# Small sums of the variance on ScalarE, and another order of the last steps, in the last group of a two-layer graph-attention kernel

## The chip, the cores and the metric

The kernel runs on the 8 cores of one Trainium2 chip. Every core takes 16 of the 128 graphs and the cores exchange nothing. The metric is the device time of the slowest core, in microseconds (us). All times of instructions below are those of core 3 of one profiled execution, counted from the start of its span.

## The reference, cut to what matters

`x` is 128 graphs of 128 nodes with 384 features, `adj` the 0/1 adjacency of each graph. Two layers of graph attention follow one another, each behind a layer norm with a ReLU and added to its input:

```
h = max(layernorm(x), 0);  x = x + L0(h, adj)
h = max(layernorm(x), 0);  x = x + L1(h, adj)
```

The change is in the end of `L1`, which is, for one graph:

```
p     = softmax(h h^T / sqrt(384));  delta = p * adj
attn  = delta / (sum(delta) + 1e-10)
ctx   = triu(attn, above the diagonal) (h W_left^T + b_left)
      + diag(attn) * (h W_self^T + b_self)
      + tril(attn, below the diagonal) (h W_right^T + b_right)
out   = relu((ctx - mean(ctx)) / sqrt(var(ctx) + 1e-12) * gamma + beta)
```

The kernel does not divide by the sum. It leaves `ctx` scaled by it, and scales the 1e-12 instead: with `z` the sum of the exponentials and `s` the sum of the masked ones, `q0 = z * 1e-10 + s`, and the inverse deviation is `(var + q0 * q0 * 1e-12) ^ -0.5`. These are the small sums of the title: one number for each of the 128 nodes of a graph.

## The kernel before, in words

A core works on its 16 graphs in 4 groups of 4 (`G = 4`). The second layer is `l1_phase`. Products are made in three matmuls from high and low parts of both operands, so each value has a high part (a cast by ScalarE, "ACT") and a low part (value less high part, by VectorE, "DVE"). In the last group the order is written out by hand, graph by graph, in `last_iteration` of each engine's block. TensorE ("PE") makes, in the order of `value_order`, for graph i the values LEFT, RIGHT and SELF, and the context i (C0 to C3): L0 R0 S0, L1 R1 S1 C0, L2 R2 S2 C1, L3 R3 C2 S3 C3. They go to 4 PSUM banks in turn.

For graph i of the last group the steps are:
- `last_high` (ACT, L1412) and `last_low` (DVE, L1672): high and low part of a LEFT or RIGHT value, from PSUM. `own_out` (ACT, L1418): the SELF value out of PSUM.
- `context_out` (DVE, L1500): `c = own * diag + context`, frees the bank; column 384 of `c` holds `s`.
- `last_variance` (DVE): `q0` (L1626), the statistics of 384 columns (L1628), `q0 * q0 * 1e-12` (L1631), their aggregate (L1635), and the sum (L1639).
- `last_inverse` (GpSimd, "POOL", L1854): the power -0.5.
- `last_centre` (DVE, L1644): `(c - mean) * gamma`. `last_end` (DVE, L1659): `c * inverse + beta`. `last_residual` (DVE, L1665): `max(c, 0) + x` into the output tile.

Between them the group before is finished: `before_centre` (ACT, L1435), `before_affine` (POOL, L1860 times gamma and L1862 plus beta) and `before_residual` (DVE, L1651). Graph 2 and graph 3 of `before_residual` let SyncE ("SP") store 3 graphs and 1 graph of the group before. `diagonals` (ACT, L1429) sums the picked diagonals of two graphs.

An engine issues its instructions in order and waits at each semaphore in its own queue. So the order in each `last_iteration` is the order on the engine, and a waiting instruction holds all that stand behind it. SP's queue stores the output (`store_last`, L1227, and L1232, L1237); the store of the very last graph is issued by ACT (L1469).

Of the kernel before, what the change touches and what calls it, by code (L numbers as in the profile page):

```python
# [29 lines left out]
ALU = mybir.AluOpType  # L30
# [981 lines left out]
def l1_phase(nc, kept, x, x2, adj_t, out):  # L1012
# [11 lines left out]
    with ExitStack() as ctx:  # L1024
# [162 lines left out]
        @block.sync  # L1187
        def _(sp):
            def iteration(t):
                if t < groups - 2:  # L1190
                    if t >= 1:

                        wait_front(sp, t - 1)
                    sp.dma_start(xin[:], x_g[t + 1]).then_inc(x_loaded, 16)
                if t == 0:
                    sp.dma_start(adj_tr[:], adj_t_g[0]).then_inc(adj_loaded, 16)
                if t < groups - 1:

                    sp.wait_ge(masks_ready, t + 1)
                    sp.dma_start(adj_tr[:], adj_t_g[t + 1]).then_inc(adj_loaded, 16)  # L1200
                if t == 0:

                    sp.wait_ge(before_step, 6)
                    sp.dma_start(x_g[groups - 2], tail_x[:]).then_inc(x2_stored, 16)

                    sp.wait_ge(x2_stored, 16 * (groups - 1))
                    sp.dma_start(tail_x[:], l0_x_g[groups - 1]).then_inc(tail_loaded, 16)
                if t == groups - 1:

                    wait_front(sp, t - 1)  # L1210
                    sp.dma_start(xin[:], x_g[t - 1]).then_inc(x_loaded, 16)
                if t >= 2:

                    sp.wait_ge(out_ready, t - 1)
                    sp.dma_start(out_g[t - 2], xres[:]).then_inc(out_stored, 16)

                    sp.wait_ge(out_stored, 16 * (t - 1))
                if 1 <= t < groups - 1:
                    sp.dma_start(xres[:], x_g[t - 1]).then_inc(xres_loaded, 16)

            for t in range(groups):
                iteration(t)

            def store_last(i):

                sp.wait_ge(last_final, i + 1)
                sp.dma_start(out[(groups - 1) * G + i], tail_x[:, i, :]).then_inc(last_stored, 16)  # L1227

            store_last(0)

            sp.wait_ge(out_ready, groups - 1)
            sp.dma_start(out_g[groups - 2][:, 0:G - 1], xin[:, 0:G - 1, :]).then_inc(out_stored, 16)  # L1232
            store_last(1)
            store_last(2)

            sp.wait_ge(out_ready, groups)
            sp.dma_start(out[(groups - 1) * G - 1], xin[:, G - 1, :]).then_inc(last_stored, 16)  # L1237

            sp.wait_ge(out_stored, 16 * (groups - 1))
            sp.wait_ge(last_stored, 16 * G)  # L1240
# [94 lines left out]
        def _(act):  # L1335
# [15 lines left out]
            def crosses(table):  # L1351
                for half in range(2):
                    bank, full, _, use = bank_of(("u", half), table)

                    act.wait_ge(full, use)
                    cross = bank[:].rearrange("p (b w j) -> p b w j", b=2, w=2)[:, :, 1, :]
                    act.copy(u_cross[:, 2 * half:2 * half + 2, :], cross).then_inc(cross_copied, 1)
# [39 lines left out]
            def last_iteration(t):  # L1397
                table = jobs(t)

                def exponentials(part):  # L1400
                    for i in range(HALF[part].start, HALF[part].stop):
                        _, _, summed, use = bank_of(("u", part), table)

                        act.wait_ge(summed, use)
                        ex = act.activation(e[:, i, :], e[:, i, :], ACT.Exp, scale=SCALE, accum_out=z_sum[:, t % 2, i:i + 1])
                    ex.then_inc(e_ready, 1)

                def last_high(w, i):
                    bank, full, _, use = bank_of(("val", w, i), table)

                    act.wait_ge(full, use)
                    act.copy(val_hi[w][:, i, 0:H], bank[:, 0:H]).then_inc(val_hi_ready, 1)  # L1412

                def own_out(i):
                    bank, full, empty, use = bank_of(("val", SELF, i), table)

                    act.wait_ge(full, use)
                    act.copy(own[:, i, 0:H], bank[:, 0:H]).then_inc(empty, 1)  # L1418

                def edges_high(part):  # L1420

                    act.wait_ge(et_masked, t + part + 1)
                    act.copy(ea_hi[:, HALF[part]], ea[:, HALF[part]]).then_inc(et_hi_ready, 1)

                def diagonals(part):

                    act.wait_ge(diag_picked, part + 1)
                    for i in range(HALF[part].start, HALF[part].stop):
                        summed = act.activation(e_diag[:, i, :], e_diag[:, i, :], ACT.Copy, accum_out=diag[:, i:i + 1])  # L1429
                    summed.then_inc(diag_ready, 1)  # L1430

                def before_centre(i):

                    act.wait_ge(inv_ready[END], t)
                    act.activation(zc[(t - 1) % 2][:, i, 0:H], c[(t - 1) % 2][:, i, 0:H], ACT.Identity, scale=inv[END][:, 3, i:i + 1],  # L1435
                                   bias=inv[END][:, 2, i:i + 1]).then_inc(z_ready[END], 1)

                crosses(table)
                last_high(LEFT, 0)
                exponentials(0)  # L1440
                last_high(RIGHT, 0)
                exponentials(1)
                edges_high(0)

                act.wait_ge(out_ready, t - 2)
                before_centre(0)
                edges_high(1)
                own_out(0)
                last_high(LEFT, 1)
                before_centre(1)  # L1450
                diagonals(0)
                last_high(RIGHT, 1)
                own_out(1)
                last_high(LEFT, 2)
                before_centre(2)
                last_high(RIGHT, 2)
                own_out(2)
                diagonals(1)
                last_high(LEFT, 3)
                before_centre(3)  # L1460
                last_high(RIGHT, 3)
                own_out(3)

            for t in range(groups - 1):
                iteration(t)
# [8 lines left out]
        def _(dve):  # L1474
# [143 lines left out]
            def last_iteration(t):  # L1618
                table = jobs(t)

                def last_variance(i):

                    _, _, landed, use = bank_of(("ctx", i), table)
                    own_c, at = c[t % 2][:, i, :], slice(i, i + 1)
                    dve.wait_ge(landed, use)
                    dve.scalar_tensor_tensor(q[:, 0, at], z_sum[:, t % 2, at], SUM_EPS, own_c[:, H:H + 1], ALU.mult,  # L1626
                                             ALU.add).then_inc(last_q, 1)
                    dve.bn_stats(stats[END][:, i, :], own_c[:, 0:H]).then_inc(last_bn, 1)  # L1628

                    dve.wait_ge(last_q, i + 1)  # L1630
                    dve.scalar_tensor_tensor(q[:, 1, at], q[:, 0, at], q[:, 0, at], num[:, N_L1_EPS, 0:1], ALU.mult,  # L1631
                                             ALU.mult).then_inc(last_eps, 1)

                    dve.wait_ge(last_bn, i + 1)
                    dve.bn_aggr(mv[END][:, i, :], stats[END][:, i, :]).then_inc(last_mv, 1)  # L1635

                    dve.wait_ge(last_eps, i + 1)
                    dve.wait_ge(last_mv, i + 1)
                    dve.tensor_tensor(q[:, 2, at], q[:, 1, at], mv[END][:, i, 1:2], ALU.add).then_inc(last_var, 1)  # L1639

                def last_centre(i):

# [70 lines left out]
                before_residual(2)  # L1713
                last_low(LEFT, 3)
                last_centre(1)
                last_end(1)
                last_low(RIGHT, 3)

                dve.wait_ge(diag_ready, t + 2)
                context_out(t, 2, table)  # L1720
                last_variance(2)
                last_residual(1)
                last_centre(2)
                context_out(t, 3, table)
                last_variance(3)
# [1 line left out]
                last_centre(3)  # L1727
                last_residual(2)
                last_end(3)
                before_residual(3)  # L1730
                last_residual(3)

            for t in range(groups - 1):
# [4 lines left out]
        def _(pool):  # L1738
# [145 lines left out]
            def last_iteration(t):  # L1884
                end_inverse(t - 1)
                pick_sides(t, 0)
                pick_diagonal(t, 0)
                before_affine(0)
                pick_sides(t, 1)
                before_affine(1)  # L1890
                last_inverse(0)
                pick_diagonal(t, 1)
                before_affine(2)
                last_inverse(1)
                before_affine(3)
                last_inverse(2)
                last_inverse(3)

# [91 lines left out]
```

## Time and profile before

| | us |
|---|---|
| median of 3 runs | 349.18 (349.02 to 349.3) |
| the profiled execution's own time | 349.06 |
| its span (core 3, the slowest) | 347.3 |
| spans of the 8 cores | 345.7 to 347.3 |
| PE busy | 331.1 (95%) |
| DVE busy | 265.4 (76%) |
| POOL busy | 206.5 (59%) |
| ACT busy | 172.1 (50%) |

The span is the time from the first to the last instruction of the core; 1.76 us of the execution's time lie around it. Busy shares are means over the whole span. The last group's work starts near 311 us and the last instruction of VectorE ends at 344.97, so all that the change touches lies in the last tenth of the span, where the shares are others.

### The profile page before, as it was taken

How to read it: one execution, taken by the hardware profiler on the slowest of the kernel's cores; microseconds unless marked ns; L12 is line 12 of the kernel's file. 1: busy time of each engine (PE TensorE's matmuls, PEld its weight loads, DVE VectorE, ACT ScalarE, POOL GpSimd, SP SyncE). 2: the span in 40 equal slices, each digit the busy share in tenths (PEclk: the TensorE clock that was granted, in tenths of full speed). 3: DMA queues.
4: the chain of work that ended last, by engine and by line, in shares of the span. 5: the costliest groups of instructions: out<-in, count | busy, mean ns of one | idle time of the engine just before them, and what ended most of it. 6: DMA issues, size and time to landing. Idle time of an engine off the chain costs nothing. (4 is left out here: it accounts for less than half of the span.)

```text
span 347.3 us, 5303 instructions; the slowest of 8 cores (345.7 to 347.3 us)
## 1 busy us (share of the span) xinstructions
PE 331.1 (95%) x1905; PEld 306.7 (88%) x1905; DVE 265.4 (76%) x567; ACT 172.1 (50%) x341; POOL 206.5 (59%) x249
## 2 busy tenths in 40 slices
PE   7999999999999999999999999979999999999990
PEld 7889879989989989989988878969989999999990
DVE  5776696747565768765868867957999889999796
ACT  1533662635439335529461779277523822846330
POOL 3114454512750893835678352639968999998961
PEclk9999999999999999999999999999999999999996
DMA  7894090020390000047200353022066010152222
GB/s 165 237 213 128 15 281 11 0 60 3 89 160 19 1 0 2 2 147 245 70 1 0 86 172 122 2 90 63 1 184 211 0 32 0 48 145 82 92 91 91
DMA packets 27337, 29.18 MB, mean 84 GB/s; under 512 B 1328, under 2 KB 27056, under 8 KB 27312
## 3 DMA queue, kind: packets, MB, share of 16 engines
q1 hardware_dynamic: 27168, 28.65, 29.0%
q8 instruction: 15, 0.25, 0.3%
q10 hardware_dynamic: 144, 0.20, 0.2%
q14 instruction: 10, 0.08, 0.1%
HBM read 23.34 MB, written 5.51 MB: 83 GB/s over the span
## 5 line engine op out<-in xcount | busy, mean ns | idle before, releaser
L932 POOL TENSOR_TENSOR val_lo<-val,val_hi 128x384 fp32r<-128x384 f32 x31 | 30.2, 982 | 41.1 <-ACT val_hi L471 40.5
L653 DVE TENSOR_TENSOR pt_lo<-pp,pt_hi 128x512 fp32r<-128x512 f32 x48 | 32.4, 683 | 27.4 <-ACT pt_hi L464 27.4
L464 ACT CAST pt_hi<-pp 128x512 fp32r<-128x512 f32 x48 | 27.9, 587 | 46.1 <-PE pp L362 46.1
L1255 PE MATMUL l_pq<-kept_w_hi,ht_split 128*128 128x384 f32 x144 | 48.9, 340 | 0.1
L1256 PE MATMUL l_pq<-kept_w_lo,ht_split 128*128 128x384 f32 x144 | 48.4, 336 | 0.0
L1257 PE MATMUL l_pq<-kept_w_hi,ht_split 128*128 128x384 f32 x144 | 48.4, 336 | 0.0
L471 ACT CAST val_hi<-val 128x384 fp32r<-128x384 f32 x32 | 16.1, 514 | 32.7 <-DVE val L666 32.5
L1255 PEld LDWEIGHTS l_pq<-kept_w_hi,ht_split 128*128 128x128 f32 x144 | 27.1, 188 | 0.5 <-DVE l_val L1491 0.5
L1256 PEld LDWEIGHTS l_pq<-kept_w_lo,ht_split 128*128 128x128 f32 x144 | 27.1, 188 | 0.0
L1257 PEld LDWEIGHTS l_pq<-kept_w_hi,ht_split 128*128 128x128 f32 x144 | 27.1, 188 | 0.0
L1817 POOL TENSOR_TENSOR l_val_lo<-l_val,l_val_hi 128x384 fp32r<-128x384 f32 x24 | 23.7, 1014 | 1.1 <-ACT l_val_hi L1340 1.1
L940 POOL TENSOR_TENSOR eu<-um 128x512 f32<-128x512 f32 x7 | 9.0, 1292 | 24.7 <-DVE um L678 24.7
L905 POOL TENSOR_TENSOR m_right<-adj_n,after 128x512 f32<-128x512 f32 x8 | 10.8, 1345 | 21.5 <-DMA adj_n<-in_adj 21.4
L360 PE MATMUL pp<-ht_hi_a,kept_w_hi 128*128 128x512 f32 x54 | 21.4, 397 | 0.8 <-DVE pt_lo L653 0.8
L362 PE MATMUL pp<-ht_hi_a,kept_w_lo 128*128 128x512 f32 x54 | 21.3, 394 | 0.0
L361 PE MATMUL pp<-ht_lo_a,kept_w_hi 128*128 128x512 f32 x54 | 21.3, 394 | 0.0
L666 DVE TENSOR_TENSOR val<-pq,bias 128x384 f32<-128x384 f32 x32 | 16.8, 549 | 5.8 <-PE pq L362 5.7
L361 PE MATMUL pp<-ht_split,w_hi 128*128 128x512 f32 x54 | 21.1, 390 | 0.0
L362 PE MATMUL pp<-ht_split,w_lo 128*128 128x512 f32 x54 | 21.1, 390 | 0.0
L360 PE MATMUL pp<-ht_split,w_hi 128*128 128x512 f32 x54 | 21.0, 389 | 0.0
L510 ACT ACTIVATE c<-c,rsum 128x384 f32<-128x384 f32 x28 | 15.0, 616 | 5.4 <-DVE rsum L693 5.4
L618 DVE BATCH_NORM_STATS2 stats<-c 128x6 f32<-128x384 f32 x28 | 14.1, 553 | 2.7 <-ACT c L510 2.7
(248 smaller groups left out, 1068.0 us busy)
## 6 DMA issues: line engine op xcount, KB each, us to landing
xres<-in_x SPq DMA_DIRECT2D x4, 768.0 KB, 5.9
xin<-x_scratch SPq DMA_DIRECT2D x4, 768.0 KB, 6.3
xin<-in_x SPq DMA_DIRECT2D x3, 768.0 KB, 8.6
x_scratch<-xres SPq DMA_DIRECT2D x3, 768.0 KB, 3.6
adj_tr<-in_adj_t SPq DMA_DIRECT2D x8, 256.0 KB, 5.8
adj_n<-in_adj SPq DMA_DIRECT2D x8, 256.0 KB, 6.8
l_xres<-x_scratch SPq DMA_DIRECT2D x2, 768.0 KB, 7.5
out<-l_xres SPq DMA_DIRECT2D x2, 768.0 KB, 4.4
```

The costliest lines, as they stand in the source:

```text
L360: pe.matmul(out, l_hi, r_hi, start=(n == 0), stop=False)
L361: pe.matmul(out, l_hi, r_lo, start=False, stop=False)
L362: mm = pe.matmul(out, l_lo, r_hi, start=False, stop=(n == last))
L464: act.copy(pt_hi[:, m, w, :], bank[:]).then_inc(pt_hi_ready[s], 1)
L471: act.copy(val_hi[:, i, 0:H], val[:, i, :]).then_inc(val_hi_ready[s], 1)
L653: dve.tensor_tensor(pt_lo[:, m, w, :], bank[:], pt_hi[:, m, w, :].bitcast(F32), ALU.subtract).then_inc(empty, 1)
L666: dve.tensor_tensor(val[:, i, :], bank[:, 0:H], bias[:, s, :], ALU.add).then_inc(empty, 1)
L932: pool.tensor_tensor(val_lo[:, i, 0:H], val[:, i, :], val_hi[:, i, 0:H].bitcast(F32), ALU.subtract).then_inc(val_lo_ready[s], 1)
L1255: pe.matmul(out_ap, l_hi, r_hi, start=(first and n == 0), stop=False)
L1256: pe.matmul(out_ap, l_hi, r_lo, start=False, stop=False)
L1257: mm = pe.matmul(out_ap, l_lo, r_hi, start=False, stop=(n == last))
L1817: pool.tensor_tensor(val_lo[w][:, i, 0:H], val[w][:, i, :], val_hi[w][:, i, 0:H].bitcast(F32), ALU.subtract).then_inc(val_lo_ready, 1)
```

## The change

On ACT, a new step `square(i)` computes `q0` and `q0 * q0` of graph i, and is put into the queue four times. `last_variance` on DVE keeps three instructions; its last one multiplies by 1e-12 and adds the variance. `before_centre(3)` goes ahead of the high part of LEFT 3 on ACT. On DVE `last_end(1)` goes from ahead of the last low part to behind the variance of graph 2, and `before_residual(3)` from near the end to ahead of `last_centre(2)`. On POOL `before_affine(3)` goes ahead of `last_inverse(1)`. On SP the store of graph 2 goes behind that of the last graph of the group before.

```
 @@ sync
             store_last(1)
-            store_last(2)
             sp.wait_ge(out_ready, groups)
             sp.dma_start(out[(groups - 1) * G - 1], xin[:, G - 1, :]).then_inc(last_stored, 16)
+            store_last(2)
 @@ scalar, last_iteration
+                def square(i):
+                    at = slice(i, i + 1)
+                    _, _, landed, use = bank_of(("ctx", i), table)
+                    act.wait_ge(landed, use)
+                    act.activation(q[:, 0, at], z_sum[:, t % 2, at], ACT.Identity, scale=SUM_EPS,
+                                   bias=c[t % 2][:, i, H:H + 1]).then_inc(last_q, 1)
+                    act.wait_ge(last_q, i + 1)
+                    act.activation(q[:, 1, at], q[:, 0, at], ACT.Identity, scale=q[:, 0, at]).then_inc(last_eps, 1)
...
                 own_out(1)
+                square(0)
                 last_high(LEFT, 2)
                 before_centre(2)
                 last_high(RIGHT, 2)
                 own_out(2)
                 diagonals(1)
+                before_centre(3)
+                square(1)
                 last_high(LEFT, 3)
-                before_centre(3)
                 last_high(RIGHT, 3)
+                square(2)
                 own_out(3)
+                square(3)
 @@ vector, last_variance
                     dve.wait_ge(landed, use)
-                    dve.scalar_tensor_tensor(q[:, 0, at], z_sum[:, t % 2, at], SUM_EPS, own_c[:, H:H + 1], ALU.mult,
-                                             ALU.add).then_inc(last_q, 1)
                     dve.bn_stats(stats[END][:, i, :], own_c[:, 0:H]).then_inc(last_bn, 1)
-                    dve.wait_ge(last_q, i + 1)
-                    dve.scalar_tensor_tensor(q[:, 1, at], q[:, 0, at], q[:, 0, at], num[:, N_L1_EPS, 0:1], ALU.mult,
-                                             ALU.mult).then_inc(last_eps, 1)
                     dve.wait_ge(last_bn, i + 1)
                     dve.bn_aggr(mv[END][:, i, :], stats[END][:, i, :]).then_inc(last_mv, 1)
                     dve.wait_ge(last_eps, i + 1)
                     dve.wait_ge(last_mv, i + 1)
-                    dve.tensor_tensor(q[:, 2, at], q[:, 1, at], mv[END][:, i, 1:2], ALU.add).then_inc(last_var, 1)
+                    dve.scalar_tensor_tensor(q[:, 2, at], q[:, 1, at], num[:, N_L1_EPS, 0:1], mv[END][:, i, 1:2], ALU.mult,
+                                             ALU.add).then_inc(last_var, 1)
 @@ vector, last_iteration
                 last_centre(1)
-                last_end(1)
                 last_low(RIGHT, 3)
                 dve.wait_ge(diag_ready, t + 2)
                 context_out(t, 2, table)
                 last_variance(2)
+                last_end(1)
                 last_residual(1)
+                before_residual(3)
                 last_centre(2)
                 context_out(t, 3, table)
                 last_variance(3)
                 last_end(2)
                 last_centre(3)
                 last_residual(2)
                 last_end(3)
-                before_residual(3)
                 last_residual(3)
 @@ gpsimd, last_iteration
                 before_affine(2)
+                before_affine(3)
                 last_inverse(1)
-                before_affine(3)
                 last_inverse(2)
```

## Rows read from the trace of the kernel before

**Rows 1.** Busy time by engine in the last stretch of work: us, then each engine (xinstructions).
```profile
340.20:345.00 4.80, 0.00 (x0) 0.00 (x0) 4.63 (x13) 0.00 (x0) 0.89 (x1) 0.56 0.22 82
```

**Rows 2.** Timeline of PE: start, us, what; last matmuls of C2, S3 and C3.
```profile
335.45 0.34 PE L1257 MATMUL l_pq<-l_val_hi,l_et_lo 128*128 128x386 f32 x1
...
337.20 0.34 PE L1257 MATMUL l_pq<-kept_w_hi,ht_split 128*128 128x384 f32 x1
...
338.81 0.34 PE L1257 MATMUL l_pq<-l_val_hi,l_et_lo 128*128 128x386 f32 x1
```

**Rows 3.** Timeline of DVE, from the context of graph 1 on.
```profile
331.60 0.60 DVE L1500 SCALAR_TENSOR_TENSOR l_c<-l_own,l_diag,l_pq 128x385 f32<-128x385 f32 x1
...
333.47 0.56 DVE L1651 SCALAR_TENSOR_TENSOR xin<-l_zc,xin 128x384 f32<-128x384 f32 x1
...
334.42 1.43 DVE L1644 SCALAR_TENSOR_TENSOR l_c<-l_c,l_mv,l_gamma 128x384 f32<-128x384 f32 x1
335.95 1.18 DVE L1659 SCALAR_TENSOR_TENSOR l_c<-l_c,l_inv,l_beta 128x384 f32<-128x384 f32 x1
```

**Rows 4.** Timeline of POOL in the same stretch.
```profile
331.34 1.21 POOL L1862 TENSOR_TENSOR l_zc<-l_zc,l_beta 128x384 f32<-128x384 f32 x1
...
334.42 1.01 POOL L1860 TENSOR_TENSOR l_zc<-l_zc,l_gamma 128x384 f32<-128x384 f32 x1
335.51 1.21 POOL L1862 TENSOR_TENSOR l_zc<-l_zc,l_beta 128x384 f32<-128x384 f32 x1
```

**Rows 5.** Timeline of DVE in the variance of graph 0, one stretch earlier.
```profile
326.27 0.89 DVE L1631 SCALAR_TENSOR_TENSOR l_q<-l_q,num 128x1 f32<-128x1 f32 x1
...
327.36 0.89 DVE L1639 TENSOR_TENSOR l_q<-l_q,l_mv 128x1 f32<-128x1 f32 x1
```

**Rows 6.** Timeline of POOL beside it.
```profile
326.13 1.02 POOL L1860 TENSOR_TENSOR l_zc<-l_zc,l_gamma 128x384 f32<-128x384 f32 x1
327.22 1.01 POOL L1862 TENSOR_TENSOR l_zc<-l_zc,l_beta 128x384 f32<-128x384 f32 x1
```

**Rows 7.** Timeline of DVE, from the context of graph 2 on.
```profile
337.53 0.60 DVE L1500 SCALAR_TENSOR_TENSOR l_c<-l_own,l_diag,l_pq 128x385 f32<-128x385 f32 x1
338.16 0.16 DVE L1626 SCALAR_TENSOR_TENSOR l_q<-l_z_sum,l_c 128x1 f32<-128x1 f32 x1
338.24 0.56 DVE L1628 BATCH_NORM_STATS2 l_stats<-l_c 128x6 f32<-128x384 f32 x1
...
338.83 0.18 DVE L1635 BATCH_NORM_AGGREGATE l_mv<-l_stats 128x2 f32<-128x6 f32 x1
339.11 0.16 DVE L1639 TENSOR_TENSOR l_q<-l_q,l_mv 128x1 f32<-128x1 f32 x1
339.19 0.55 DVE L1665 SCALAR_TENSOR_TENSOR xres<-l_c,xres 128x384 f32<-128x384 f32 x1
339.66 0.61 DVE L1644 SCALAR_TENSOR_TENSOR l_c<-l_c,l_mv,l_gamma 128x384 f32<-128x384 f32 x1
340.19 0.61 DVE L1500 SCALAR_TENSOR_TENSOR l_c<-l_own,l_diag,l_pq 128x385 f32<-128x385 f32 x1
...
344.42 0.55 DVE L1665 SCALAR_TENSOR_TENSOR xres<-l_c,xres 128x384 f32<-128x384 f32 x1
```

**Rows 8.** Timeline of POOL: inverse of graph 3; in brackets idle time before, and releaser.
```profile
342.02 0.89 POOL L1854 TENSOR_TENSOR l_inv<-l_q,num 128x1 f32<-128x1 f32 x1 [1.87 <-DVE l_q L1639]
```

**Rows 9.** Groups of ACT instructions by form: count, busy us, mean ns of one.
```profile
L1435 ACT ACTIVATE l_zc<-l_c,l_inv 128x384 f32<-128x384 f32 x4 | 2.9, 713 | 0.0
...
L1379 ACT ACTIVATE c<-c,l_tail_rsum 128x384 f32<-128x384 f32 x4 | 2.1, 601 | 0.0
...
L1429 ACT ACTIVATE l_e_diag<-l_e_diag 128x128 f32<-128x128 f32 x4 | 1.2, 305 | 0.9 <-POOL l_e_diag L1865 0.9
...
L1423 ACT CAST l_m_lr<-l_et 128x256 fp32r<-128x256 f32 x2 | 0.8, 402 | 0.4 <-DVE l_et L1678 0.4
```

**Rows 10.** Timeline of ACT: the end of the second pair of diagonals.
```profile
331.09 0.19 ACT L1429 ACTIVATION_READ_ACCUMULATOR l_e_diag<-l_e_diag 128x1 f32 x1
```

**Rows 11.** Timeline of ACT's queue: the issue of the last store.
```profile
345.00 0.37 ACTq L1469 DMA_DIRECT2D out<-xres  x1
```

More of the change, by code:

```diff
@@ L1233, in _ @@
             store_last(1)
-            store_last(2)
             sp.wait_ge(out_ready, groups)
             sp.dma_start(out[(groups - 1) * G - 1], xin[:, G - 1, :]).then_inc(last_stored, 16)
+            store_last(2)
             sp.wait_ge(out_stored, 16 * (groups - 1))
@@ L1436, in before_centre, with square @@
                                    bias=inv[END][:, 2, i:i + 1]).then_inc(z_ready[END], 1)
+                def square(i):
+                    at = slice(i, i + 1)
+                    _, _, landed, use = bank_of(("ctx", i), table)
+                    act.wait_ge(landed, use)
+                    act.activation(q[:, 0, at], z_sum[:, t % 2, at], ACT.Identity, scale=SUM_EPS,
+                                   bias=c[t % 2][:, i, H:H + 1]).then_inc(last_q, 1)
+                    act.wait_ge(last_q, i + 1)
+                    act.activation(q[:, 1, at], q[:, 0, at], ACT.Identity, scale=q[:, 0, at]).then_inc(last_eps, 1)
                 crosses(table)
@@ L1453, in last_iteration @@
                 own_out(1)
+                square(0)
                 last_high(LEFT, 2)
@@ L1458, in last_iteration @@
                 diagonals(1)
+                before_centre(3)
+                square(1)
                 last_high(LEFT, 3)
-                before_centre(3)
                 last_high(RIGHT, 3)
+                square(2)
                 own_out(3)
+                square(3)
             for t in range(groups - 1):
@@ L1625, in last_variance @@
                     dve.wait_ge(landed, use)
-                    dve.scalar_tensor_tensor(q[:, 0, at], z_sum[:, t % 2, at], SUM_EPS, own_c[:, H:H + 1], ALU.mult,
-                                             ALU.add).then_inc(last_q, 1)
                     dve.bn_stats(stats[END][:, i, :], own_c[:, 0:H]).then_inc(last_bn, 1)
-                    dve.wait_ge(last_q, i + 1)
-                    dve.scalar_tensor_tensor(q[:, 1, at], q[:, 0, at], q[:, 0, at], num[:, N_L1_EPS, 0:1], ALU.mult,
-                                             ALU.mult).then_inc(last_eps, 1)
                     dve.wait_ge(last_bn, i + 1)
@@ L1638, in last_variance @@
                     dve.wait_ge(last_mv, i + 1)
-                    dve.tensor_tensor(q[:, 2, at], q[:, 1, at], mv[END][:, i, 1:2], ALU.add).then_inc(last_var, 1)
+                    dve.scalar_tensor_tensor(q[:, 2, at], q[:, 1, at], num[:, N_L1_EPS, 0:1], mv[END][:, i, 1:2], ALU.mult,
+                                             ALU.add).then_inc(last_var, 1)
                 def last_centre(i):
@@ L1715, in last_iteration @@
                 last_centre(1)
-                last_end(1)
                 last_low(RIGHT, 3)
@@ L1721, in last_iteration @@
                 last_variance(2)
+                last_end(1)
                 last_residual(1)
+                before_residual(3)
                 last_centre(2)
@@ L1729, in last_iteration @@
                 last_end(3)
-                before_residual(3)
                 last_residual(3)
@@ L1893, in last_iteration @@
                 before_affine(2)
+                before_affine(3)
                 last_inverse(1)
-                before_affine(3)
                 last_inverse(2)
```

## The prediction

> **What bounds the kernel now.** I read the shares first (PE busy 95%), then the chain of waits, which ends in a long run of DVE pieces, and then the timelines of each engine over those pieces. In the last 4.80 us of work DVE is busy 4.63, PE and ACT not at all, POOL for one instruction [rows 1]. DVE is already late when graph 2's context arrives: PE ends C2 at 335.45 + 0.34 = 335.79 [rows 2], and DVE reads it at 337.53 [rows 7], 1.74 later. From there to its end, 344.42 + 0.55 = 344.97, it never waits for PE: C3 ends at 338.81 + 0.34 = 339.15 [rows 2] and is read at 340.19 [rows 7]. The last store is issued by ACT at 345.00 [rows 11], and the span of 347.3 ends 2.3 later. So DVE's queue from 331.60 on sets the end, and a change is worth what it takes off that queue, down to the time at which PE delivers.
>
> Where DVE loses time there: `last_centre(1)` took 1.43 and `last_end(1)` 1.18 [rows 3], where the same centre took 0.61 for graph 2 [rows 7]. Beside them POOL made `before_affine(3)`, 334.42 to 335.43 and 335.51 to 336.72 [rows 4]. The centre ended at 335.85, which is POOL's first end plus 0.42. The same in small: a 128x1 instruction of DVE with two operands in SBUF took 0.89, up to the end of POOL's 1.02 beside it, and again 0.89 in the next [rows 5, 6]. So in this trace a DVE instruction with two SBUF operands stands still while POOL's tensor_tensor runs. The reverse shows too: POOL's second took 1.21 instead of 1.01 when DVE got in first, and ended 335.51 + 1.21 = 336.72, that is 1.29 after DVE had begun to stream at 335.43 [rows 4].
>
> **The change, part by part.** I go through DVE's queue with start-to-start steps of rows 7: centre, end or context 0.53 (339.66 to 340.19), residual 0.47 (339.19 to 339.66), low part 0.47 as the residual of the same length, 0.64 where the next needs the result of a context or an end (337.53 to 338.16, rounded up).
>
> *ACT and POOL, before_affine(3).* ACT has finished the diagonals at 331.28 [rows 10], so `before_centre(3)` runs from there for 0.71 [rows 9], done at 332.0. POOL ends graph 2's affine at 331.34 + 1.21 = 332.55 [rows 4] and starts graph 3's at 332.63 (gap 0.08 as at 335.43 to 335.51). Its first half runs to 333.65. That is 1.8 sooner than before, and `last_inverse(1)` moves behind it.
>
> *DVE, graph 1.* Start at 331.60 as before; I cost what changes ahead of it (graph 0's variance) at nothing, since `last_residual(0)` waits there for POOL anyway, and what that could shift (0.1) is absorbed below. Statistics 331.60 + 0.64 = 332.24, aggregate + 0.59 = 332.83 (338.24 to 338.83, rows 7), last sum + 0.28 = 333.11 (338.83 to 339.11). It has two SBUF operands and stands until 333.65. Then comes `before_residual(2)` at 333.63 (before: 333.47, rows 3), and POOL's plus-beta asks from 333.73 on. DVE is there first: the gap of 0.08 on POOL is enough, by 335.43. I take that DVE gets in. So `before_residual(2)` is not held, the low part of LEFT 3 starts at 334.10, and POOL's instruction ends 1.29 after DVE began to stream at 333.70, 334.99. `last_centre(1)`, due at 334.57, stands until 334.99 and ends 0.42 later at 335.41. The low part of RIGHT 3 starts at 335.34 and the context of graph 2 could start at 335.81. PE delivers at 335.79, with the 0.04 of a semaphore 335.83. So it starts at 335.83, not at 337.53: 1.70 sooner. Of the 1.70, 1.0 is the stall of the centre less what is now paid for the sum and the centre, and the rest is `last_end(1)` that left this stretch with its own stall.
>
> *PE.* C3 waited for the low part of RIGHT 3, which ended at 337.60; now it ends at 335.9. Matmuls follow each other by 0.175 (335.45 to 337.20 are ten of them), so C3, six more, would end at 337.20 + 6 x 0.175 + 0.34 = 338.59 instead of 339.15. DVE asks for it later (below), so this is worth nothing by itself.
>
> *DVE, graph 2 on.* context 335.83; statistics 336.47; aggregate 337.06; sum 337.34; next 337.46 (0.12, as the sum is now a three-operand form; 0.08 before). `last_end(1)` 337.46, its result is needed at once: 338.11. `last_residual(1)` to 338.58, `before_residual(3)` to 339.05, `last_centre(2)` to 339.58. Context of graph 3 at 339.58 (C3 is there since 338.59), statistics 340.22, aggregate 340.81, sum 341.09, next 341.24. `last_end(2)` to 341.77, `last_centre(3)` to 342.30, `last_residual(2)` to 342.77. `last_end(3)` needs the inverse, which POOL has at 341.25 + 0.04 + 0.89 = 342.18 [rows 8]: in time. Its result is needed at once, 0.65: 343.42. `last_residual(3)` + 0.55 = 343.97. Before: 344.97. Gain 1.00 = 1.70 less 0.70: `last_end(1)` 0.65 now stands in this stretch, the two adjacent end and residual cost 0.12 once more, and L1626's slot of 0.08 [rows 7] is saved twice, of which the longer sum takes half back. So the move of the small sums by itself saves DVE hardly anything: the slot of L1631 lay in the wait for the statistics.
>
> *The squares on ACT.* No row shows one. Bounds: 0.19, the 128x1 read [rows 10], and 0.71 [rows 9]. A row of 128 columns took 0.305, one of 256 0.402, so 127 columns are some 0.10; a second operand that is a column of numbers cost 0.713 - 0.601 = 0.11 [rows 9]. I take 0.305 - 0.10 + 0.11 = 0.32 each. Graph 2: context out at 336.43, square starts 336.47, 0.32, a wait on itself 0.05, 0.32, a semaphore 0.04: 337.20, and DVE wants it at 337.34. Hidden by the statistics, with 0.14 to spare. At 0.19 as hidden; at 0.71 each the pair comes at 337.98, 0.64 late, and as much for graph 3. The Trainium skill, ScalarE: Activation LUTs, section "What ACT_TABLE_LOAD costs", has 280 ns for an activation with one pointer operand before its columns; by that estimate the pair comes some 0.08 sooner than with mine, and the sum is the same. What queues behind the squares: the high part of LEFT 3 behind `square(1)`, done at 332.24 + 0.73 = 332.97, before PE has L3 at 335.45 - 16 x 0.175 + 0.34 = 332.99 (C2 has 6 matmuls, R3 has 10); `own_out(3)` behind `square(2)`, done 337.2, while S3 ends at 337.20 + 0.34 = 337.54 [rows 2]. Neither waits.
>
> *SP.* The store of graph 3 of the group before is issued with `before_residual(3)`, 339.13 instead of 344.5; graph 2's at 343.3. Each queue position still opens before the next is due, and the last store stays ACT's: 343.97 + 2.3. I cost it at nothing; without the neighbours it could land up to 0.2 sooner.
>
> **Sum.** 349.06 - 1.00 = 348.06 against the profiled execution; the median of the runs is 0.12 above that, so 348.2.
>
> **The rivals.**
> 1. *POOL gets in first* at 333.65, because two waits stand ahead of `before_residual(2)`. Then it stands until POOL's plus-beta ends at 333.73 + 1.01 = 334.74, ends 335.16; low part 335.09, centre 335.56, low part 336.09, context of graph 2 at 336.56: 0.73 of the gain is gone, 0.27 left, 348.9. For it: the second 0.89 in rows 5, where DVE came 0.14 late and stood through a whole instruction. Against: here only 0.00 to 0.03 lie between. The Trainium skill, SBUF — State Buffer, section "SBUF: two separate sides", says that whoever starts first keeps the shared ports for the whole instruction; the 0.89 rows agree, and by that rule this is an all-or-nothing case.
> 2. *ACT's pair is late and the kernel gets slower.* Place: the last sum of graphs 2 and 3, DVE standing with all its queue behind it. It decides once a square takes over 0.39 and turns the sign when the lateness reaches 0.50 twice, a square of 0.64. At 0.71 each the price is 2 x 0.64 = 1.28, so 0.28 over before: 349.5. For it: the isolated two-operand rows at 0.71. Against: they carry 384 columns. Half of it, 0.45 each, would leave 0.75 of gain: 348.4.
> 3. *The centre no longer stands at all*, or the two adjacent pairs cost less, and the stores land sooner: another 0.2 to 0.4, 347.9.
>
> **How the numbers follow.** Forecast 0.55, rival 1 0.22, rival 2 with a time above the kernel before 0.07, small lateness of ACT 0.08, rival 3 0.08. A measurement tells 0.2% (0.7 us) from no change. The forecast (gain 1.0) and rival 3 lie beyond it, less what the other cores may differ by; rival 1 lies within. Faster 0.58, same 0.35, slower 0.07. The likeliest case alone is 347.9 to 348.5; the range for 8 in 10 is 347.6 to 349.2, which takes in rival 1 with some spread and leaves out the upper end of rival 2.
>
> **What would show it.** Right: L1651 of graph 2 at 0.56 and POOL's L1862 beside it at over 1.2; the centre of graph 1 under 0.9; the context of graph 2 within 0.1 of C2's end; 0.28 from aggregate to sum; ACT's small instructions at about 0.3; DVE's end at 343.9 to 344.1 less whatever shifts before 325. Wrong: L1651 at about 1.5 (rival 1); a gap of over 0.4 ahead of the sum (rival 2); any loss ahead of 325, where the change has no instruction; or a last store that takes over 2.3.

## The result and the profile after

The changed kernel took 348.88 us (median of 22 runs), the kernel before 349.58 on the same chips (22 runs): a ratio of 0.9979, 95% interval 0.997 to 0.9987. So it is faster by 0.73 us, between 0.45 and 1.05. Three of the 22 runs of the changed kernel fell into a slower state of the chip (371 to 380 us), which the kernel before shows too in the experiments below (371 to 383 us); ratios and intervals leave such runs out, and without these three the median is 348.83. Of the absolute number, 348.88 against the 348.2 forecast, 0.40 is the kernel before, whose median over more runs is 349.58 and not 349.18. The profiled execution took 348.00, its span 346.3 on core 6, the slowest. That this is 0.06 from the forecast's 348.06 is luck: the part that the change touches became 0.86 shorter in it (below), not 1.00, and the median of the runs lies 0.83 to 0.88 above it.

Spans differ by up to 2 us between cores and executions, and most of that lies before the last group. To read the last group alone I use one more measure, called **the tail** below: from the start of VectorE's context of graph 0 to the end of its last instruction. Of the kernel before it is 344.97 - 325.08 = 19.89 on core 3, and 19.86 to 19.91 on all eight cores. Nothing was lost ahead of it: graph 0's context starts at 322.90 to 324.89 on the eight cores of the changed kernel, before at 323.46 to 325.08. The context's line of before, in VectorE's timeline (start, duration, engine, line, operation):

```profile
325.08 0.61 DVE L1500 SCALAR_TENSOR_TENSOR l_c<-l_own,l_diag,l_pq 128x385 f32<-128x385 f32 x1
```

After, VectorE's timeline on core 6 (L1514 is the context, L1640 the statistics, L1643 the aggregate, L1647 the last sum, L1653 the centre, L1668 the end, L1660 the residual of the group before, L1674 the last residual; in brackets the idle time before and what ended it):

```profile
324.89 0.61 DVE L1514 SCALAR_TENSOR_TENSOR l_c<-l_own,l_diag,l_pq 128x385 f32<-128x385 f32 x1
...
331.15 0.62 DVE L1514 SCALAR_TENSOR_TENSOR l_c<-l_own,l_diag,l_pq 128x385 f32<-128x385 f32 x1 [0.20 <-PE l_pq L1257]
...
332.69 0.22 DVE L1647 SCALAR_TENSOR_TENSOR l_q<-l_q,num,l_mv 128x1 f32<-128x1 f32 x1
332.82 0.55 DVE L1660 SCALAR_TENSOR_TENSOR xin<-l_zc,xin 128x384 f32<-128x384 f32 x1
...
333.84 0.82 DVE L1653 SCALAR_TENSOR_TENSOR l_c<-l_c,l_mv,l_gamma 128x384 f32<-128x384 f32 x1
335.11 0.56 DVE L1681 TENSOR_TENSOR l_val_lo<-l_pq,l_val_hi 128x384 fp32r<-128x384 f32 x1 [0.44 <-ACT l_val_hi L1412]
335.75 0.62 DVE L1514 SCALAR_TENSOR_TENSOR l_c<-l_own,l_diag,l_pq 128x385 f32<-128x385 f32 x1
...
339.53 0.61 DVE L1514 SCALAR_TENSOR_TENSOR l_c<-l_own,l_diag,l_pq 128x385 f32<-128x385 f32 x1
...
342.72 0.61 DVE L1668 SCALAR_TENSOR_TENSOR l_c<-l_c,l_inv,l_beta 128x384 f32<-128x384 f32 x1
343.36 0.56 DVE L1674 SCALAR_TENSOR_TENSOR xres<-l_c,xres 128x384 f32<-128x384 f32 x1
```

The tail is 343.92 - 324.89 = 19.03, and 19.03 to 19.04 on all cores: 0.86 shorter. The centre that took 1.43 [rows 3] takes 0.82. Graph 2's context starts 335.75 - 324.89 = 10.86 behind graph 0's, where before it was 337.53 - 325.08 = 12.45 [rows 7]: 1.59 sooner. VectorE now has idle time ahead of it, 0.44 for ScalarE's high part of RIGHT 3, for which ScalarE itself waited for PE; before, the brackets there were empty. So in this stretch VectorE now runs at the pace of PE. From that context to the end it is 8.17, before 7.44.

GpSimd beside it, the affine steps of graphs 2 and 3 and the inverses:

```profile
330.61 1.21 POOL L1871 TENSOR_TENSOR l_zc<-l_zc,l_beta 128x384 f32<-128x384 f32 x1
331.78 1.02 POOL L1869 TENSOR_TENSOR l_zc<-l_zc,l_gamma 128x384 f32<-128x384 f32 x1
332.88 1.37 POOL L1871 TENSOR_TENSOR l_zc<-l_zc,l_beta 128x384 f32<-128x384 f32 x1
334.20 0.88 POOL L1863 TENSOR_TENSOR l_inv<-l_q,num 128x1 f32<-128x1 f32 x1
```

Compare [rows 4]: the last pair is done 2.3 sooner within the tail (334.25 - 324.89 = 9.36 against 336.72 - 325.08 = 11.64), and its second half is 1.37 long because VectorE's L1660 got in at 332.82. ScalarE's squares of graph 2 and what stands behind them:

```profile
336.40 0.29 ACT L1443 ACTIVATE l_q<-l_z_sum,l_c 128x1 f32<-128x1 f32 x1 [1.32 <-DVE l_c L1514]
336.72 0.30 ACT L1446 ACTIVATE l_q<-l_q 128x1 f32<-128x1 f32 x1
337.39 0.48 ACT L1418 COPY l_own<-l_pq 128x384 f32<-128x384 f32 x1 [0.37 <-PE l_pq L1257]
...
343.95 0.37 ACTq L1483 DMA_DIRECT2D out<-xres  x1
```

The pair ends at 337.02; VectorE takes the sum at 337.27. From the last store's issue to the end of the span it is 346.3 - 343.95 = 2.35 on this core, before 2.30 [rows 11].

### The profile page after: what moved, and what is told of

Its sections match the earlier page's. It is cut to its first block and busy times, and to the rows that moved or that the text cites. A ratio compares the mean times of both kernels' runs of the same rounds, so it can differ in the third digit from the quotient of the medians.

```text
span 346.3 us, 5303 instructions; the slowest of 8 cores (344.3 to 346.3 us)
## 1 busy us (share of the span) xinstructions
PE 331.1 (96%) x1905; PEld 307.6 (89%) x1905; DVE 261.8 (76%) x559; ACT 174.6 (50%) x349; POOL 207.0 (60%) x249
## 5 line engine op out<-in xcount | busy, mean ns | idle before, releaser
L940 POOL TENSOR_TENSOR eu<-um 128x512 f32<-128x512 f32 x7 | 10.0, 1434 | 25.5 <-DVE um L678 25.5
```

## The experiments

Two theories stood at the start. **The ports**: what the change removes is time for which VectorE's instructions with two SBUF operands stand still beside GpSimd's affine steps, and the small sums on ScalarE matter because they take such instructions out of that stretch and bring the centre ahead of it. **The moves**: that was the prediction's account, in which the sums save VectorE hardly anything and the 1.70 by which graph 2's context was to come sooner come from the early affine step and the moved end. Each part was taken back, or done alone. Times are ratios to the kernel before on the same chip; where several kernels differ by less than their intervals, the tail decides, which agrees to 0.05 over the eight cores of each kernel, with one core of one kernel excepted (below).

| kernel | tail | graph 2's context behind graph 0's | ratio, 95% interval |
|---|---|---|---|
| before | 19.89 | 12.45 | |
| the change | 19.03 | 10.86 | 0.9979 (0.997 to 0.9987) |
| change, sums back on VectorE | 19.63 to 19.68 | 11.38 to 11.41 | 0.9996 (0.9984 to 1.0008) |
| change, end of graph 1 back | 18.75 | 11.23 | 0.9967 (0.9954 to 0.9979) |
| change, affine step back | 19.04 | 10.85 | 0.9985 (0.9973 to 0.9996) |
| change, residual back | 18.91 | 10.85 | 0.9974 (0.9953 to 0.9996) |
| before, sums on ScalarE only | 18.63 | 11.24 | 0.9953 (0.9938 to 0.9967) |
| before, end of graph 1 moved only | 19.27 to 19.31 | 11.13 to 11.18 | 0.9982 (0.9958 to 1.0006) |
| before, last affine step on one column | 18.47 to 18.52 | 11.02 to 11.07 | 0.9959 (0.9936 to 0.9982) |
| change, a third activation per square | 19.06 | 10.85 | 0.9974 (0.9955 to 0.9993) |

**The sums back on VectorE.** In the changed kernel:

```
-                    # (ScalarE) square(0) ... square(3)
                     # (VectorE) last_variance
+                    dve.scalar_tensor_tensor(q[:, 0, at], z_sum[:, t % 2, at], SUM_EPS, own_c[:, H:H + 1], ...)
                     dve.bn_stats(...)
+                    dve.scalar_tensor_tensor(q[:, 1, at], q[:, 0, at], q[:, 0, at], num[:, N_L1_EPS, 0:1], ...)
                     dve.bn_aggr(...)
-                    dve.scalar_tensor_tensor(q[:, 2, at], q[:, 1, at], num[:, N_L1_EPS, 0:1], mv[END][:, i, 1:2], ...)
+                    dve.tensor_tensor(q[:, 2, at], q[:, 1, at], mv[END][:, i, 1:2], ALU.add)
```

> The changed kernel with the small sums back on VectorE; its moves are kept. Measure: the tail, from the start of graph 0's context on VectorE to the end of its last instruction, 19.89 us before and 19.03 after. Theory (the ports): VectorE's two 128x1 instructions with two SBUF operands each stand through one of GpSimd's affine instructions, which now come in the variance of graph 1, so graph 2's context comes about 1.0 later: tail 19.8 to 20.1, the time is that of the kernel before, or slower by up to 0.1. Rival (what the prediction said: the sums save VectorE hardly anything by themselves, the moves do the work): tail 19.05 to 19.3, the time within 0.2 of the changed kernel.

The tail is 19.65, between both ranges, so neither forecast held in size: 0.62 of the 0.86 goes, not all of it. Its VectorE timeline in graph 1's variance, and GpSimd's:

```profile
332.65 0.33 DVE L1636 SCALAR_TENSOR_TENSOR l_q<-l_z_sum,l_c 128x1 f32<-128x1 f32 x1
332.91 0.55 DVE L1638 BATCH_NORM_STATS2 l_stats<-l_c 128x6 f32<-128x384 f32 x1
333.38 0.58 DVE L1641 SCALAR_TENSOR_TENSOR l_q<-l_q,num 128x1 f32<-128x1 f32 x1
333.88 0.17 DVE L1645 BATCH_NORM_AGGREGATE l_mv<-l_stats 128x2 f32<-128x6 f32 x1
334.15 0.89 DVE L1649 TENSOR_TENSOR l_q<-l_q,l_mv 128x1 f32<-128x1 f32 x1
```
```profile
332.92 1.02 POOL L1870 TENSOR_TENSOR l_zc<-l_zc,l_gamma 128x384 f32<-128x384 f32 x1
334.02 1.01 POOL L1872 TENSOR_TENSOR l_zc<-l_zc,l_beta 128x384 f32<-128x384 f32 x1
```

The mechanism is the one that the ports theory expected: two 128x1 instructions end with GpSimd's two (333.94 and 335.03), 0.58 and 0.89 for what takes 0.16 to 0.20 alone. What was set too high is the price: the centre, held to 0.82 in the changed kernel, no longer stands here (0.60), and VectorE had 0.44 to spare ahead of graph 2's context.

**The sums on ScalarE and nothing else.** To the kernel before: `square` and its four calls on ScalarE (`square(1)` here ahead of `last_high(LEFT, 3)`, with `before_centre(3)` left behind that), `last_variance` as in the change, no move.

> The kernel before with the small sums on ScalarE and nothing else changed. Theory (the ports): graph 1's sum comes before GpSimd's last affine step begins, so the centre of graph 1 gets in ahead of it, the end of graph 1 still stands once (about 0.7): graph 2's context about 1.0 to 1.2 sooner than before, tail 18.6 to 18.9, time 1.0 to 1.3 under the kernel before, which is below the whole change. Rival (the moves do the work): tail 19.6 to 19.9, time within 0.3 of before.

18.63 on all cores, at the low end of the ports' range and far from the rival's. This part alone is worth more in the tail than the whole change. In whole time the ratio beside the kernel before is 0.9953 here, 1.64 us and so more than the 1.0 to 1.3 expected, but in a second series on one chip it does not differ from the change (last experiment). Its VectorE and GpSimd timelines:

```profile
332.58 0.22 DVE L1647 SCALAR_TENSOR_TENSOR l_q<-l_q,num,l_mv 128x1 f32<-128x1 f32 x1
...
333.73 0.61 DVE L1653 SCALAR_TENSOR_TENSOR l_c<-l_c,l_mv,l_gamma 128x384 f32<-128x384 f32 x1
334.44 1.19 DVE L1668 SCALAR_TENSOR_TENSOR l_c<-l_c,l_inv,l_beta 128x384 f32<-128x384 f32 x1
```
```profile
333.91 1.31 POOL L1869 TENSOR_TENSOR l_zc<-l_zc,l_gamma 128x384 f32<-128x384 f32 x1 [0.23 <-ACT l_zc L1435]
```

The centre starts 0.18 ahead of GpSimd's gamma and takes 0.61; in the kernel before both started at 334.42 [rows 3, 4] and it took 1.43. The end of graph 1 still stands once (1.19). Graph 2's context comes 12.45 - 11.24 = 1.21 sooner, at no cost behind it.

**The end of graph 1 back in its place.**

```
                 last_centre(1)
+                last_end(1)
                 last_low(RIGHT, 3)
...
                 last_variance(2)
-                last_end(1)
                 last_residual(1)
```

> The changed kernel with the end of graph 1 back ahead of the low part of RIGHT 3. Theory: with GpSimd's affine done early nothing stalls it; it fills the 0.44 for which VectorE waits there for ScalarE's high part, but only from 335.1 on (the inverse), so graph 2's context comes about 0.4 later and 0.65 leaves the stretch behind it: tail 18.7 to 18.85. Rival (the prediction's: the end of graph 1 had to leave this stretch): tail 19.1 to 19.6.

18.75: the theory's range, and 0.28 better than the change. Graph 2's context is 0.37 later, but 0.65 leaves the stretch behind it.

**The affine step back in its old places.**

```
                 # (GpSimd)
                 before_affine(2)
-                before_affine(3)
                 last_inverse(1)
+                before_affine(3)
                 # (ScalarE)
-                before_centre(3)
                 square(1)
                 last_high(LEFT, 3)
+                before_centre(3)
```

> The changed kernel with the affine step of graph 3 of the group before back in its old places on ScalarE and GpSimd. Theory: with the sums on ScalarE and the end of graph 1 moved, nothing with two SBUF operands stands in its old window but the centre of graph 1, which gets in first or has time to spare (VectorE waits 0.44 for the high part): tail 19.0 to 19.1, no change of time. Rival (taking the affine out of the centre's way is what brought the gain): the centre at 1.4 again, graph 2's context 0.2 to 0.7 later, tail 19.25 to 19.8.

19.04: beside the other parts the early affine step is worth nothing. The centre of graph 1 took 0.61 from 334.06, ahead of GpSimd's gamma at 334.24, and VectorE waited 0.66 for the high part instead of 0.44, so what the centre won went into that wait:

```profile
334.06 0.61 DVE L1653 SCALAR_TENSOR_TENSOR l_c<-l_c,l_mv,l_gamma 128x384 f32<-128x384 f32 x1
335.33 0.56 DVE L1681 TENSOR_TENSOR l_val_lo<-l_pq,l_val_hi 128x384 fp32r<-128x384 f32 x1 [0.66 <-ACT l_val_hi L1412]
```
```profile
334.24 1.31 POOL L1869 TENSOR_TENSOR l_zc<-l_zc,l_gamma 128x384 f32<-128x384 f32 x1 [0.22 <-ACT l_zc L1435]
```

**The last affine step on one column.** In `before_affine` of the kernel before: `z = zc[...][:, i, 0:1]` for graph 3, gamma and beta cut alike. So this kernel leaves gamma and beta out for 383 columns of that graph.

> The kernel before, with GpSimd's last affine step (graph 3 of the group before) on 1 column instead of 384; so gamma and beta are left out for the other 383 columns of that graph. Order, waits and VectorE's instructions are those of the kernel before. Theory (the ports): nothing stands on GpSimd there, the centre of graph 1 takes 0.6 instead of 1.43 and the end of graph 1 0.6 instead of 1.18, graph 2's context comes 1.46 sooner, tail 18.4 to 18.5 (before 19.89). Rival (the two were long for another reason, ScalarE's or PE's traffic): they stay over 1.1 each, tail over 19.6.

The tail is 18.47 to 18.52, the centre 0.61 and the end 0.62, with every VectorE instruction and every wait that of the kernel before:

```profile
335.29 0.61 DVE L1644 SCALAR_TENSOR_TENSOR l_c<-l_c,l_mv,l_gamma 128x384 f32<-128x384 f32 x1
336.00 0.62 DVE L1659 SCALAR_TENSOR_TENSOR l_c<-l_c,l_inv,l_beta 128x384 f32<-128x384 f32 x1
```

So the 1.43 and 1.18 of [rows 3] were GpSimd's doing, and worth about 1.4 (19.89 - 18.47 = 1.42).

**The moved end alone.** To the kernel before: only `last_end(1)` behind `last_variance(2)`.

> The kernel before with only the end of graph 1 moved behind the variance of graph 2. Theory (the ports): its own stall of 0.6 goes, the centre's of 0.85 stays: graph 2's context 11.17 after graph 0's (before 12.45), tail 19.3. Rival (an engine other than VectorE holds graph 2's context, so that nothing is won): tail 19.8 to 19.9.

19.27 to 19.31 as expected; the centre took 1.43 again. Alone the move gains 0.6, beside the sums on ScalarE it costs 0.28: both take away the same stall.

**The residual of graph 3 back near the end**, with SP's two last stores in their old order.

> The changed kernel with the residual of graph 3 of the group before back between the last two instructions of VectorE, and its store back behind graph 2's. Theory: it fills the 0.12 that the last residual otherwise waits for the end before it, tail 18.9 (changed kernel 19.03), and the last store lands as long after VectorE's end as before (2.3 to 2.4), so 0.1 faster. Rival (taking its store out of the end is worth something): 2.5 or more between VectorE's end and the span's end, and slower than the changed kernel.

18.91 as expected, so that move costs 0.12 of the tail. Between VectorE's end and the end of the span lie 2.34 to 2.44 on six cores, 2.57 and 2.67 on two, where the changed kernel has 2.30 to 2.38 on all. A few hundredths of this are the order of the stores: over all cores of the fourteen traces of this case the mean is 2.42 with SP's old order (six traces) and 2.37 with the new (eight), and over 2.5 lie 7 of 48 cores and 2 of 64. So of the 0.12 that the move costs, some 0.05 may come back by the store; the ratios (0.9974 and 0.9979) do not tell the two kernels apart. Why single cores go over 2.5 is open.

**A third activation in each square.**

```
-                    act.wait_ge(last_q, i + 1)
+                    act.wait_ge(last_q, 2 * i + 1)
+                    act.activation(q[:, 0, at], q[:, 0, at], ACT.Identity).then_inc(last_q, 1)
+                    act.wait_ge(last_q, 2 * i + 2)
```

> The changed kernel with a third, needless activation (a copy of the first sum onto itself) in each of ScalarE's squares. In the changed kernel the pair was there 0.21 ahead of VectorE's last sum. Theory (ScalarE's pair is hidden with that margin): the third costs 0.33 and so 0.12 on graph 2 and 0.12 on graph 3, tail 19.27. Rival (VectorE waits for ScalarE already): 0.33 twice, tail 19.69.

19.06: not even the 0.12 twice; neither forecast held. The added one had neither scale nor bias from a column and took 0.20, so with its 0.03 of wait it nearly fits in the margin:

```profile
338.26 0.20 ACT L1446 ACTIVATE l_q<-l_q 128x1 f32<-128x1 f32 x1
338.50 0.30 ACT L1448 ACTIVATE l_q<-l_q 128x1 f32<-128x1 f32 x1
```

So ScalarE's pair is hidden, and the price that I gave the third was that of an activation with a column operand, 0.29.

**A better order, and both once more.** On one chip: the changed kernel, the changed kernel with `before_residual(3)` behind `last_centre(1)`, that kernel with two ends put into VectorE's waits for its own aggregate, and the sums alone. The edits of the third against the changed kernel (the second has those of `before_residual(3)` alone):

```
                 last_centre(1)
+                before_residual(3)
                 last_low(RIGHT, 3)
...
-                last_variance(2)
-                last_end(1)
+                last_variance(2, lambda: last_end(1))    # between aggregate and last sum
                 last_residual(1)
-                before_residual(3)
...
-                last_variance(3)
-                last_end(2)
+                last_variance(3, lambda: last_end(2))
```

> The changed kernel once more, beside the three below on one chip: tail 19.03 to 19.05, time 0.7 to 0.9 under the kernel before.

> The changed kernel with the residual of graph 3 of the group before put behind the centre of graph 1, into the 0.44 for which VectorE waits there for ScalarE's high part. Theory (VectorE's queue behind graph 2's context sets the end): it costs nothing there and 0.47 leaves the end: tail 18.56 to 18.6. Rival (PE sets the end once graph 2's context is early): tail 18.9 to 19.0.

> As the one before, and the end of graph 1 between the aggregate and the last sum of graph 2, the end of graph 2 between those of graph 3: VectorE waits 0.2 there for its own result. Theory: graph 3's context 13.87 after graph 0's (changed kernel 14.64), tail 18.1 to 18.2, about 1.7 under the kernel before; the inverse of graph 3, 0.34 later, just comes in time. Rival (the later inverse is what the end then waits for): graph 3's end stands for it, tail 18.4 to 18.6.

> The kernel before with only the small sums on ScalarE, once more beside the whole change: tail 18.63, time 1.2 to 1.6 under before and 0.3 to 0.6 under the whole change.

| kernel | tail | median, us (before: 348.62) | ratio, 95% interval |
|---|---|---|---|
| the change | 19.03 | 347.60 | 0.9962 (0.9942 to 0.9983) |
| residual in the gap | 18.57 | 347.23 | 0.9963 (0.9949 to 0.9977) |
| and both ends in the waits | 18.10, on core 7 18.57 | 347.26 | 0.9963 (0.995 to 0.9976) |
| sums on ScalarE only | 18.63 | 347.48 | 0.9966 (0.9953 to 0.9978) |

The tails are as forecast but for one core, so VectorE's queue behind graph 2's context does set the end. The times do not separate these four, and the expected differences of time did not show: steps of 0.4 to 0.5 us are 0.13% each, and the intervals are 0.2 to 0.4% wide. The sums alone were to be 0.3 to 0.6 under the whole change and lie 0.12 under it by the medians; the order with both ends moved was to be about 1.7 under the kernel before and lies 1.36 under it. All four are faster than the kernel before; that the order with both ends moved, 0.93 shorter than the change in seven tails, is also faster as a whole is not shown. On its core 7, the slowest of that execution, the inverse was not in time, and there the rival came true:

```profile
341.58 0.62 DVE L1669 SCALAR_TENSOR_TENSOR l_c<-l_c,l_inv,l_beta 128x384 f32<-128x384 f32 x1 [0.44 <-POOL l_inv L1862]
```
```profile
340.22 1.33 POOL L1862 TENSOR_TENSOR l_inv<-l_q,num 128x1 f32<-128x1 f32 x1 [2.19 <-DVE l_q L1648]
```

GpSimd's power took 1.33 there, beside VectorE's centre and residual in succession, and 0.85 to 0.86 on the other seven cores, where the same instructions stood in the same order and started as far apart. So this order leaves the inverse no room, and a core can lose 0.47 by it. The order with the residual in the gap alone has 18.57 on all eight cores without that risk.

## Why the prediction was right, and where it was not

The forecast was a gain of 1.00; the tail gave 0.86 and the time 0.73 (0.45 to 1.05). By its own steps:

- **What bounds it**: right. VectorE's queue sets the end; it stood for GpSimd, 1.42 in all, and with that gone (one column) or with work moved into gaps the end follows one for one, as far as PE allows at graph 2's context.
- **Graph 0 and its variance, "at nothing"**: missed. Graph 1's context starts 331.15 - 324.89 = 6.26 behind graph 0's, before 6.52 [rows 3]. The 0.26 is lost again ahead of graph 2's context, as the prediction had said of the 0.1 it allowed. The wait in which it is lost was not in the forecast: there the low part of RIGHT 3 followed the centre at once, at 335.34; in the trace VectorE stands 0.44 for ScalarE's high part.
- **Who gets in first**: right. L1660 took 0.55 and GpSimd's plus-beta beside it 1.37; rival 1 did not happen. It was as close as I had it: L1660 begins 0.06 ahead of plus-beta (332.82 and 332.88), in the forecast 0.10 (333.63 and 333.73). What differs is the small sum ahead of it, which with graph 1 sooner is not held (0.22).
- **The 1.70 at graph 2's context**: 1.59. The term that was off is PE's hand-over, 0.04 in the sum. C2's last matmul in the changed kernel ends at 335.27 + 0.34 = 335.61 and VectorE starts at 335.75, 0.14 later; for C1 it was 0.10. The split of the 1.70 was wrong: it gave 1.0 to the stall of the centre and the rest to `last_end(1)`. Moved alone, the end brings graph 2's context 12.45 - 11.17 = 1.28 sooner.

```profile
335.27 0.34 PE L1257 MATMUL l_pq<-l_val_hi,l_et_lo 128*128 128x386 f32 x1
```

- **The 0.70 given back behind it**: 8.17 - 7.44 = 0.73. Every step of that queue holds to 0.02: 0.28 from aggregate to sum, 0.64 behind an end whose result is needed at once.
- **The squares**: 0.29 and 0.30 where 0.32 was estimated, and with the 0.04 of a semaphore 337.27 - 337.02 - 0.04 = 0.21 to spare where the forecast had 0.14. Rival 2 did not happen; 0.23 more per pair cost 0.03.
- **Which part brings the gain**: wrong, and this is the step that matters for use. "The move of the small sums by itself saves DVE hardly anything" counted their slots on VectorE (0.08) and neither the holds beside GpSimd that leave with them, which it had read itself for graph 0 [rows 5], nor what they did to the order against GpSimd. Alone the sums bring 1.26 of tail; without them the moves bring 0.24. Of the moves the affine step brings nothing, the end costs 0.28 and the residual 0.12, each beside the rest. The sum came out near the truth since it was made over the whole queue of the changed kernel; the account of it did not, since no kernel with one part was gone through. By that account a kernel with the sums alone would have been forecast near the kernel before, and it has the shorter tail of the two.
- **Stores**: right in that the last store takes no longer: 2.35 on this core for 2.30. The small gain that it allowed for is there too: from VectorE's end to the span's end the mean over the eight cores is 2.35, before 2.44.

The Trainium skill, SBUF — State Buffer, section "SBUF: two separate sides", has the pair of ports as a lock that the first holds for its whole instruction. For GpSimd's 128x384 instructions the runs agree: held 128x1 instructions of VectorE took 0.58 and 0.89, each up to the end of GpSimd's, whatever was left of it. For its 128x1 power they do not: L1660, with two SBUF operands, began while a power ran and took its usual 0.56, and there the measurement counts (last section). By the Trainium skill, ScalarE: Activation LUTs, section "What ACT_TABLE_LOAD costs", a column operand adds about 93 ns; 0.29 against 0.20 agrees.

## What to carry to other kernels

Where VectorE and GpSimd work side by side on SBUF, cost an instruction of VectorE by whether it has two SBUF operands and what GpSimd runs at that moment, not by its length alone: here a 128x1 sum beside GpSimd took 0.89, more than a 128x384 centre by itself (0.61). Go through the queue once for each part of a change by itself, as parts that remove the same stall do not add up, and a part may cost what another has already won. Work that must be done anyway belongs in front of the wait for the matrix engine's result, not behind it.

## What I had not expected of the hardware

GpSimd's power on 128x1 is not 0.80 to 0.90 long by itself. In the changed kernel the first took 0.55, with no two-operand instruction of VectorE under way when it began; beside one it took 0.85 to 0.88, and on one core of the filled order 1.33:

```profile
328.33 0.55 POOL L1863 TENSOR_TENSOR l_inv<-l_q,num 128x1 f32<-128x1 f32 x1
```
```profile
328.39 0.56 DVE L1660 SCALAR_TENSOR_TENSOR xin<-l_zc,xin 128x384 f32<-128x384 f32 x1 [0.43 <-POOL l_zc L1871]
```

The fourteen traces hold 448 such powers. The 80 that began beside no VectorE instruction with two SBUF operands took 0.55 or 0.56. Of the 368 that began beside one, 367 ended 0.40 to 0.43 after that instruction ended, whatever was left of it. So VectorE holds GpSimd too. But a power did not hold VectorE: in all 80 of the first kind the residual of the group before, with two SBUF operands, began 0.06 to 0.08 behind the power and took its usual 0.56.

The one exception is the 1.33. VectorE's centre had ended at 340.67, and the power ended at 341.55, which is 0.42 after the next instruction of VectorE with two SBUF operands:

```profile
340.58 0.55 DVE L1675 SCALAR_TENSOR_TENSOR xres<-l_c,xres 128x384 f32<-128x384 f32 x1
```

So GpSimd was held by two in succession there. Why it was not on the seven other cores is open, and no run tried it. In the changed kernel the last power ends 0.51 before its use (341.35 + 0.86 = 342.21, the end of graph 3 at 342.72); only in the filled order does it lie on the path.
